# First weight unit in two halves, early loads in another order and on other queues, key and query evictions one engine each, in a two-layer cross-attention block

### What does this kernel compute?

```python
def layer0(x, ctx, own_mask, cross_mask):          # 16 heads of 16, D = 256
    h = layernorm(x, ln1_s, ln1_b)
    q, k, v = split(h @ w_qkv + b_qkv, 3)
    x = x + attention(q, k, v, own_mask) @ w_ao + b_ao
    h = layernorm(x, ln2_s, ln2_b)
    k, v = split(ctx @ w_kv + b_kv, 2)
    x = x + attention(h @ w_q + b_q, k, v, cross_mask) @ w_co + b_co
    return x + gelu(layernorm(x, ln3_s, ln3_b) @ w1 + b1) @ w2 + b2
    # attention: softmax(q k^T / 4 * mask - 10000 (1 - mask)) v

def layer1(x, ctx):                                # 16 heads of 128, twice
    for n in (1, 2):
        h = layernorm(x, lnn_scale, lnn_offset)
        # one key and one value vector (bias_k, bias_v) are appended per head
        x = x + cross_attention(h, ctx, wq, bq, wk, bk, wv, bv, wo, bo, bias_k, bias_v)
    return x + gelu(layernorm(x) @ w_fc1 + b_fc1) @ w_fc2 + b_fc2
```

### What does the change do?

The first unit held the query and key weights of the self-attention. It becomes two units of 512 columns (256 KB), keys first, each used only up to its width; there are now 45 units. The low parts of both halves are made by VectorE instead of GpSimd. `small` and `bv_raw` are issued from ScalarE's queue, and the other early loads from SyncE's in a new order: the context now stands behind three units, ahead of the masks. The bias rows, which were one row in DRAM broadcast to 128 partitions at load, lie 128 times in DRAM; two of the eight rows are loaded first. The store of the layer-1 bias differences to DRAM, from which they are broadcast back, moves from ScalarE's queue to SyncE's. `K0` is taken from PSUM by VectorE alone and `Q0` by ScalarE alone, where each took one part of both; the scores of a part wait for that part alone. The split of the context stands ahead of `Q0` instead of `K0`. The split of the first unit now stands ahead of `z` and thus of the normalisation on VectorE; the addition of the first bias row on GpSimd moves from `turn` to `ctx0`. The first two warm-ups are 10 and 3 transposes instead of 13 and 8.

```diff
+FIRST_ROWS = 2
 ROWS = ("bv01", "bo01", "bv02", "bo02", "b02", "bo11", "bo12", "b12")
...
-    s = norm_steps(0) + [("set_up",), ("K0", SELF), ("Q0", SELF), ("mask",), ("bias_rows",)]
+    s = norm_steps(0) + [("set_up",), ("K0", SELF), ("Q0", SELF), ("bias_rows",), ("mask",), ("bias_keys",)]
     s += narrow_steps(SELF)
...
 SPLITS_BEFORE = {
-    ("z", 0): 2, ("E0", SELF, 0): 2, ("E0", SELF, 1): 1, ("T0", SELF, 1): 1, ("O0", SELF, 1): 1, ("T0", SELF, 3): 1,
+    ("z", 0): 1, ("K0", SELF): 2, ("E0", SELF, 0): 2, ("E0", SELF, 1): 1, ("T0", SELF, 1): 1, ("O0", SELF, 1): 1, ("T0", SELF, 3): 1,
     ("O0", SELF, 3): 2, ("S0", CROSS, 0): 1, ("E0", CROSS, 1): 1, ("T0", CROSS, 3): 1, ("O0", CROSS, 3): 1,
...
 }
-LO_BY_DVE = {("kv", 8), ("w2", 0, 0), ("kv", 9), ("kv", 11), ("qo", 12)}
+LO_BY_DVE = {("self", "k"), ("self", "q"), ("kv", 8), ("w2", 0, 0), ("kv", 9), ("kv", 11), ("qo", 12)}
 SINGLES_BEFORE = {
-    ("split_c",): ("K0", SELF), ("K0", CROSS): ("ctx0", SELF, 1), ("V0", SELF): ("T0", SELF, 0),
+    ("split_c",): ("Q0", SELF), ("K0", CROSS): ("ctx0", SELF, 1), ("V0", SELF): ("T0", SELF, 0),
     ("V0", CROSS): ("S0", CROSS, 0),
...
 WARM_BEFORE = {
-    ("turn", 0): 13, ("K0", SELF): 8, ("turn", 5): 23, ("up", 1, 0): 9,
+    ("turn", 0): 10, ("K0", SELF): 3, ("turn", 5): 23, ("up", 1, 0): 9,
 }
...
-USES = {("self", "qk"): (("K0", SELF), ("Q0", SELF)), ("self", "vo"): (("V0", SELF), ("out0", SELF)),
+USES = {("self", "k"): (("K0", SELF), ("K0", SELF)), ("self", "q"): (("Q0", SELF), ("Q0", SELF)), ("self", "vo"): (("V0", SELF), ("out0", SELF)),
         ("cross", "kv"): (("K0", CROSS), ("V0", CROSS)), ("cross", "qo"): (("Q0", CROSS), ("out0", CROSS))}
...
 UNITS = [st[1] for st in STEPS if st[0] == "split"]
+WIDTHS = {u: UNIT // 2 if u in (("self", "k"), ("self", "q")) else UNIT for u in UNITS}
...
         full = signal("fill_full", FILLS)
-        act_took = signal("act_took", [f for f in FILLS if f[0] in ("K", "Q") or f[0] in ("K0", "Q0") and f[2] == 1])
-        dve_took = signal("dve_took", [f for f in FILLS if f[0] in ("V", "V0") or f[0] in ("K0", "Q0") and f[2] == 0])
+        act_took = signal("act_took", [f for f in FILLS if f[0] in ("K", "Q", "Q0")])
+        dve_took = signal("dve_took", [f for f in FILLS if f[0] in ("V", "V0", "K0")])
         S_full = signal("S_full", SCORES)
...
                     lo_wait(sp, UNITS[n - STAGES])
-                sp.dma_start(stage[n % STAGES][:, :], dram["w_units"][n, :, :]).then_inc(unit_loaded[n % STAGES], DMA)
+                n_w = WIDTHS[UNITS[n]]
+                sp.dma_start(stage[n % STAGES][:, 0:n_w], dram["w_units"][n, :, 0:n_w]).then_inc(unit_loaded[n % STAGES], DMA)
...
-                if chunk == 0:
-                    sp.wait_ge(bv_stored, DMA)
                 if chunk >= 2:
...
             sp.dma_start(x[:, :, :], dram["x"].rearrange("(t p) d -> p t d", p=P)).then_inc(x_loaded, DMA)
-            sp.dma_start(small[:, :], dram["small"]).then_inc(small_loaded, DMA)
             load_unit(0)
             load_unit(1)
-            sp.dma_start(rows[:, 0, :], dram["rows"][0:D].partition_broadcast(P)).then_inc(first_row_loaded, DMA)
+            load_unit(2)
+            sp.dma_start(c_raw[:, :, :], dram["cT"].rearrange("(k p) t -> p k t", p=P)).then_inc(c_loaded, DMA)
             sp.dma_start(masks[:, :], dram["masks"]).then_inc(masks_loaded, DMA)
-            sp.dma_start(c_raw[:, :, :], dram["cT"].rearrange("(k p) t -> p k t", p=P)).then_inc(c_loaded, DMA)
-            load_unit(2)
-            sp.dma_start(bv_raw[:, :, :], dram["bv_xv"]).then_inc(bv_loaded, DMA)
-            sp.dma_start(rows[:, 1:, :].rearrange("p r d -> p (r d)"), dram["rows"][D:].partition_broadcast(P)).then_inc(rows_loaded, DMA)
             load_unit(3)
+            sp.dma_start(rows[:, 0:FIRST_ROWS, :], dram["rows"][:, 0:FIRST_ROWS, :]).then_inc(first_rows_loaded, DMA)
+            load_unit(4)
+            sp.wait_ge(set_up.sem, set_up.after("bv"))
+            sp.dma_start(dram["bv_scratch"].rearrange("(h n) -> h n", n=HD1), bv_raw[:, 0, :]).then_inc(bv_stored, DMA)
+            load_unit(5)
+            sp.wait_ge(bv_stored, DMA)
             load_bias_rows(0)
-            load_unit(4)
-            load_unit(5)
+            load_unit(6)
+            sp.dma_start(rows[:, FIRST_ROWS:, :], dram["rows"][:, FIRST_ROWS:, :]).then_inc(rows_loaded, DMA)
+            load_unit(7)
             load_bias_rows(1)
             chunk = 2
-            for n in range(6, len(UNITS)):
+            for n in range(8, len(UNITS)):
                 load_unit(n)
...
                         pool.tensor_tensor(rstd[:, t:t + 1], rstd[:, t:t + 1], power[:, t:t + 1], ALU.pow).then_inc(rstd_done.sem, 1)
-                elif kind == "turn" and key[0] == 0:
-
-                    pool.wait_ge(rows_loaded, DMA)
+                elif st == ("ctx0", SELF, 0):
+
+                    pool.wait_ge(first_rows_loaded, DMA)
                     pool.wait_ge(z_done.sem, z_done.after(("z", 0, NT - 1)))
...
         def _(act):
+            act.dma_start(small[:, :], dram["small"]).then_inc(small_loaded, DMA)
+            act.dma_start(bv_raw[:, :, :], dram["bv_xv"]).then_inc(bv_loaded, DMA)
+
             def step(st):
                 kind, key = st[0], st[1:]
-                if kind == "bias_rows":
-
-                    act.wait_ge(set_up.sem, set_up.after("bv"))
-                    act.dma_start(dram["bv_scratch"].rearrange("(h n) -> h n", n=HD1), bv_raw[:, 0, :]).then_inc(bv_stored, DMA)
-                elif kind == "split":
+                if kind == "split":
                     u = key[0]
...
                         wait_used(act, UNITS[n - RING])
-                    act.activation(unit(u)[0][:, :], raw(u)[:, :], ACT.Copy).then_inc(unit_hi.sem, 1)
+                    n_w = WIDTHS[u]
+                    act.activation(unit(u)[0][:, 0:n_w], raw(u)[:, 0:n_w], ACT.Copy).then_inc(unit_hi.sem, 1)
                 elif kind == "split_c":
...
                                        scale=col(f"ln{n}_s", p), bias=col(f"ln{n}_b", p)).then_inc(h_hi.sem, 1)
-                elif kind == "K0":
-
-                    act.wait_ge(full.sem, full.after(st + (1,)))
-                    act.wait_ge(set_up.sem, set_up.after("bias masks"))
-                    for i in range(HEAD_GROUPS):
-                        last = act.activation(k0[:, 1, i, :], filled(st + (1,))[:, 0:T], ACT.Identity,
-                                              scale=const("group")[:, i:i + 1], bias=bk_grp[:, key[0] - 1, i:i + 1])
-                    last.then_inc(act_took.sem, 1)
                 elif kind == "Q0":
-                    act.wait_ge(full.sem, full.after(st + (1,)))
-                    for i in range(2):
-                        last = act.activation(q0[:, 1, :, i, :], by_seq(filled(st + (1,))[:, 0:T]), ACT.Identity,
-                                              scale=const("parity")[:, i:i + 1], bias=bq_par[:, key[0] - 1, i:i + 1])
-                    last.then_inc(act_took.sem, 1)
+                    if key[0] == SELF:
+                        act.wait_ge(set_up.sem, set_up.after("bias masks"))
+                    for p in range(KD):
+                        act.wait_ge(full.sem, full.after(st + (p,)))
+                        for i in range(2):
+                            last = act.activation(q0[:, p, :, i, :], by_seq(filled(st + (p,))[:, 0:T]), ACT.Identity,
+                                                  scale=const("parity")[:, i:i + 1], bias=bq_par[:, key[0] - 1, p, i:i + 1])
+                        last.then_inc(act_took.sem, 1)
                 elif kind == "E0":
...
                     dve.wait_ge(small_loaded, DMA)
+                    dve.tensor_tensor(bq_par[:, :, :, :].rearrange("p w k e -> p (w k) e"), col("bq01", 0, 2 * KD).unsqueeze(2).to_broadcast([P, 2 * KD, 2]),
+                                      const("parity").unsqueeze(1).to_broadcast([P, 2 * KD, 2]), ALU.mult).then_inc(set_up.sem, 1)
+                elif kind == "bias_keys":
                     dve.tensor_tensor(bk_rel[:, :], col("bk1", 0, LAYERS * NH), col("xk1", 0, LAYERS * NH), ALU.subtract).then_inc(set_up.sem, 1)
-                    for n in range(2):
-                        dve.tensor_scalar(bq_par[:, n, :], const("parity"), col(f"bq0{n + 1}", 1), None, ALU.mult)
-                        last = dve.tensor_scalar(bk_grp[:, n, :], const("group"), col(f"bk0{n + 1}", 1), None, ALU.mult)
-                    last.then_inc(set_up.sem, 1)
                 elif kind == "split" and key[0] in LO_BY_DVE:
...
                     dve.wait_ge(unit_hi.sem, unit_hi.after(key[0]))
-                    dve.tensor_tensor(lo[:, :], raw(key[0])[:, :], hi[:, :].bitcast(F32), ALU.subtract).then_inc(unit_lo[True].sem, 1)
+                    n_w = WIDTHS[key[0]]
+                    dve.tensor_tensor(lo[:, 0:n_w], raw(key[0])[:, 0:n_w], hi[:, 0:n_w].bitcast(F32), ALU.subtract).then_inc(unit_lo[True].sem, 1)
                 elif kind == "stats" and key[0] == 0:
```

(53 more changed lines are left out.)

### Where does the old version spend its time?

The page is one execution under the profiler, slowest core; times in us unless marked ns, Lnnn a source line. Parts: engine busy times, 40 slices in busy tenths (PEclk is TensorE's granted clock), DMA queues, the critical chain, the costliest instruction groups (busy, mean ns, idle before and its releaser), DMA issues.

```text
span 222.7 us, 4383 instructions; the slowest of 8 cores (219.0 to 222.7 us)
## 1 busy us (share of the span) xinstructions
PE 201.2 (90%) x1709; PEld 189.2 (85%) x1709; DVE 142.3 (64%) x331; ACT 136.7 (61%) x274; POOL 105.6 (47%) x62
## 2 busy tenths in 40 slices
PE   1786986998998998999999999999999999988994
PEld 1674975997987997998898999997999999887993
DVE  3182976458889677899465565618577656547681
ACT  2338239735476836975669867788536988751830
POOL 4355745951404183499504456438950268126400
PEclk9966799699999999999999999999999999999999
DMA  5993899400493235386810623225371232000001
GB/s 114 182 305 131 149 349 274 176 3 0 88 377 103 80 109 191 118 227 195 271 43 1 191 96 113 78 97 188 116 245 38 79 113 79 0 3 0 1 3 47
DMA packets 8437, 27.70 MB, mean 124 GB/s; under 512 B 928, under 2 KB 2144, under 8 KB 8416
## 3 DMA queue, kind: packets, MB, share of 16 engines
q1 hardware_dynamic: 8368, 27.39, 40.8%
q10 hardware_dynamic: 48, 0.02, 0.0%
HBM read 27.13 MB, written 0.28 MB: 123 GB/s over the span
## 4 chain that ended last, share of the span: by engine, by line
PE 61%; DMA 12%; ACT 9%; DVE 7%; POOL 5%; issue 2%; SPq 2%; DVEq 0%; ACTq 0%
PE fill L254 28%; PE acc L254 14%; PE C L993 7%; DMA heads<-in_cT 5%; DMA stage<-in_w_units 5%; POOL ring_lo L471 4%; PE S L972 4%; ACT ring_hi L516 3%; PE C L922 2%; PE fill L930 2%; ACT scores L557 2%; PE PT L982 1%; PE PT L910 1%; DVE z L661 1%; DMA bv_scratch<-bv_raw 1%
## 5 line engine op out<-in xcount | busy, mean ns | idle before, releaser
L471 POOL TENSOR_TENSOR ring_lo<-stage,ring_hi 128x1024 fp32r<-128x1024 f32 x39 | 94.4, 2435 | 91.4 <-ACT ring_hi L516 91.3
L516 ACT ACTIVATE ring_hi<-stage 128x1024 fp32r<-128x1024 f32 x44 | 45.8, 1062 | 11.2 <-DMA stage<-in_w_units 11.1
L254 PE MATMUL fill<-hT_hi,ring_hi 128*128 128x256 f32 x108 | 32.6, 306 | 3.2 <-POOL ring_lo L471 2.5
L254 PE MATMUL fill<-hT_hi,ring_lo 128*128 128x256 f32 x108 | 30.5, 287 | 0.0
L254 PE MATMUL fill<-hT_lo,ring_hi 128*128 128x256 f32 x108 | 29.1, 292 | 0.0
L777 DVE SCALAR_TENSOR_TENSOR ctxT_lo<-C,small_sb,ctxT_hi 128x256 fp32r<-128x256 f32 x32 | 14.0, 479 | 18.9 <-ACT ctxT_hi L595 18.9
L254 PEld LDWEIGHTS fill<-hT_hi,ring_hi 128*128 128x128 f32 x108 | 21.1, 196 | 5.0 <-POOL ring_lo L471 2.7
L574 ACT ACTIVATE kT_early<-fill,bk_rel 128x256 f32<-128x256 f32 x28 | 11.7, 471 | 18.2 <-PE fill L254 18.2
L254 PEld LDWEIGHTS fill<-hT_hi,ring_lo 128*128 128x128 f32 x108 | 21.2, 196 | 0.0
L254 PE MATMUL fill<-ring_hi,c_hi 128*128 128x256 f32 x68 | 20.8, 306 | 0.0
L254 PEld LDWEIGHTS fill<-hT_lo,ring_hi 128*128 128x128 f32 x108 | 20.2, 195 | 0.3
(11 more groups left out here) (109 smaller groups left out, 493.4 us busy)
## 6 DMA issues: line engine op xcount, KB each, us to landing
stage<-in_w_units SPq DMA_DIRECT2D x44, 512.0 KB, 4.3
bv_rel<-bv_scratch SPq DMA_DIRECT2D x4, 512.0 KB, 6.1
rows_sb<-in_rows SPq DMA_DIRECT2D x1, 896.0 KB, 12.8
x_sb<-in_x SPq DMA_DIRECT2D x1, 256.0 KB, 2.7
heads<-in_cT SPq DMA_DIRECT2D x1, 256.0 KB, 11.9
out<-x_sb SPq DMA_DIRECT2D x2, 128.0 KB, 1.8
small_sb<-in_small SPq DMA_DIRECT2D x1, 188.0 KB, 3.7
masks<-in_masks SPq DMA_DIRECT2D x1, 160.0 KB, 10.7
```

The source lines that it names most:

```text
L254: done = pe.matmul(out, weights(a, part), moving(b, part), start=(first and n == 0), stop=(last and n == len(products) - 1))
L471: pool.tensor_tensor(lo[:, :], raw(key[0])[:, :], hi[:, :].bitcast(F32), ALU.subtract).then_inc(unit_lo[False].sem, 1)
L516: act.activation(unit(u)[0][:, :], raw(u)[:, :], ACT.Copy).then_inc(unit_hi.sem, 1)
```

### What were the times without the change?

| | |
|---|---|
| median of 3 runs | 225.39 us (222.96 to 225.46) |
| profiled execution, span of the slowest core (4) | 222.7 us |
| spans of the eight cores | 219.0 to 222.7 us |
| PE busy | 201.2 us, 90% |
| DVE busy | 142.3 us, 64% |
| ACT busy | 136.7 us, 61% |
| POOL busy | 105.6 us, 47% |
| mean granted TensorE clock, core 4 | 0.969 |

### What happened to the run time?

The edit saved 1.4% of the run time.

The kernel changed takes 221.68 us, median of 4 runs (220.84 to 222.77), against 224.29 for the kernel before on the same chip (222.96 to 225.46, 4 runs): a ratio of 0.986 with a 95% interval of 0.9821 to 0.9899. The profiled execution's span is 219.2 on its slowest core (3), where before it was 222.7.

The account below looks back on a forecast made before the run. The prediction took TensorE to bound most of the span, but not the first forty microseconds, where the change acts; 225.4 - 4.3 (scores) - 2.2 (units) + 0.3 (costs) = 219.2 us, between 215.8 and 222.8.

Parts of the forecast that it names:

- Scores 4.3 sooner, counted as 4.3 saved: Opening: first scores start near 14.9 instead of 19.26, and the 4.3 comes off the total.
- Units sooner, 2.2: Behind the opening: fifth and sixth units asked for some 6 sooner; 2.2 saved of 3.5 in two ScalarE waits.
- the landing at 33.35: Third gate of the opening: the fifth unit, asked for after the bias rows' DRAM round trip, lands at 33.35.
- The 0.3 against it: Opening: two 1.27 key evictions in a row on VectorE, shorter warm-up and a store SyncE waits for cost 0.3.
- TensorE's later work starts that much sooner: After the opening: TensorE's work is the same and starts sooner by what was saved; no size of its own.
- The rival that the forecast named: Context lands no sooner than 15.5 and later GpSimd-paced phases give the rest back: 225.5; within 2% had 0.26.
- The context as the gate of the scores: Opening: context landing, its split and one query part on ScalarE set the scores' start, near 14.9.
- the 13 that was put down: Opening: the context, ahead of masks and rows, lands near 13 instead of 15.82.
- The keys' product started at 10.80 and not at 9.5: Opening: with the first split halved, the first keys' product starts near 9.5 instead of 11.97.
- z came at 8.56 instead of 7.5: Opening: VectorE waits for the first unit before normalising, so z moves from 5.07 to about 7.5.

Follow-up runs that it names:

- second measurement: The changed kernel itself, unaltered, measured again beside the kernel before on one chip: ratio 0.9843 (0.9806 to 0.988).
- the scores 2.4 later: Changed kernel with K0 and Q0 again shared by VectorE and ScalarE, scores waiting for all queries, as before: ratio 0.9883 (0.9806 to 0.996).

### Why was the prediction right in its range and wrong in its sum?

The forecast was 219.2, between 215.8 and 222.8; the time measured was 221.68 beside 224.29 for the kernel before, and in a second measurement 222.19 beside 225.98. The range held it and the direction was right, but the gain is 1.4 to 1.6% and not the 2.7% of the sum, and the likelier class (faster by over 2%, given 0.71) did not come.

**The main cause.** The earlier request for the weight units behind the opening gives the whole of the measured gain. In the kernel before, SyncE issued the fifth unit at 21.11, behind a wait of 13.2 for a small store to DRAM, with DMA busy for only 0.20 of 19 to 23. Of that wait 10.1 was ScalarE coming to the store in its own work and 3.1 the store's trip. Asking for two units ahead of that wait in the kernel before, with nothing else changed, gave a ratio of 0.9848 (0.9814 to 0.9883), beside 0.9843 (0.9806 to 0.988) for the whole change on the same chip. All the rest of the change with these units late gave 1.0028 (0.9999 to 1.0058).

**Scores 4.3 sooner, counted as 4.3 saved.** This is the step that failed. The scores did start sooner, by 2.9 on the slowest cores (19.26 to 16.40) and 3.4 at VectorE's first step on the mean core (20.5 to 17.1). But ScalarE takes its instructions in order, and the second exponential of the self-attention stands behind the split of the fifth unit. With the new opening and the units late, ScalarE waited there for 4.0 to 7.9, and the scores' lead of 2.5 on the mean core (20.5 to 18.0) was worth nothing: there the two savings do not add, and the later arrival counts. With the units early and the scores late, all of the gain was there. Why the early scores added nothing to the early units is less clear. Against the kernel with only the two requests moved, the changed kernel asked for these units later, at 16 to 18 and not at 8 to 13, ScalarE waited for units for 5.1 between 19 and 48 and not for 1.4 (means of eight cores), and TensorE's granted clock from 30 to 40 was 0.74 and not 0.99. The forecast had neither of the two.

**Units sooner, 2.2.** The right mechanism at about the right size. The fifth and sixth unit were asked for 5.1 and 4.1 sooner (21.11 to 16.02, 21.58 to 17.45), not some 6. The term was counted as the part of two waits of ScalarE (1.66 and 1.85) not hidden by VectorE. Moving the two requests alone brought 3.75 on the slowest core (225.98 to 222.23) and 1.8 on the mean core span (220.91 to 219.13). The forecast took the landing at 33.35 for that of the fifth unit; it is the sixth's, issued at 21.58, and the fifth was split from 29.99. Nothing in the sum hangs on it.

**The 0.3 against it** (two key evictions in a row on VectorE, the shorter warm-up, a store that SyncE waits for) was not measured by itself. The two evictions do stand in the chain of waits, from 12.85 to 15.41, ahead of that store.

**TensorE's later work starts that much sooner.** This held for what lies behind the add after the first output projection: from there to the end it is 173.0 to 173.5 on every core, before and after. Ahead of it the later work did not keep the lead. The rival that the forecast named, later phases that give the gain back because they are tuned to splits that GpSimd paces, did not come behind the add.

**The context as the gate of the scores.** Wrong gate. It landed at 12.16 (asked for at 2.66, 9.5 to land), sooner than the 13 that was put down, and its split at 12.90 held nobody: ScalarE then waited 1.80 for the queries' product, which TensorE, busy without a gap from 10.80, had not done before. What set the scores was the row of half unit, normalisation, turn, keys' and queries' product. The keys' product started at 10.80 and not at 9.5, since the half unit landed at 7.26 and z came at 8.56 instead of 7.5. Putting the normalisation ahead of that split brought z 1.3 sooner on the mean core and the add after the first output projection 0.1 sooner.

**What remains of the lead.** The lead was 6.7 at the third transpose (37.34 to 30.63) and 3.6 at the add (49.61 to 46.03). In between ScalarE waits 1.16 and 2.43 for units, with DMA at 0.89 to 0.95 of its time and 246 to 320 GB/s from 23 to 40. The Trainium skill, "HBM Reference", in its specifications for TRN2, puts the share of one of two streaming cores at about 358 GB/s; this stretch averages 284, so the trace shows a busy queue below that figure, and not that it is the bound. Loading 1,280 KB of bias rows behind more units took the two waits away, but the add moved by 0.4 to 1.6 only and the ratio of 0.9812 (0.9742 to 0.9882) overlaps that of the change. What stood next in that kernel's way, by its trace, is TensorE at the lower clock: from 30 to 40 it was busy for 8.7 to 9.1 of 10 on every core, at a granted clock of 0.66 to 1.00, and the add came at 42.5 on the core at 1.00, at 44.1 to 44.3 on three at 0.83 and at 44.9 to 45.6 on four at 0.66. An estimate from these rows: the mean clock of 0.77 instead of 0.99 cost about 2, as much as is missing of this kernel's lead over the one with only the two requests moved (2.8 at VectorE's first step on the scores, 0.9 at the add). It rests on the cores of one execution; what lowers the clock there, and what the early scores would bring without it, stays open.

### What carries over to other kernels?

An in-order engine that prepares weights between steps of the critical work turns a late load into a wait of everything behind it. Before shortening the opening, look for the first load request that stands behind a wait which has nothing to do with it; here moving two requests ahead of the wait for a store was worth as much as the whole rewrite. Look also at what the awaited engine does first: most of that wait was not the store. The Trainium skill, "DMA: Bandwidth & Descriptors", in its rules for kernel authors, says to issue a DMA early and wait for it late; the kernel with the two requests moved, at 0.9848, is that rule, measured. Savings upstream and downstream of a common wait are not to be added: find the latest arrival at it for each. And compare the granted clock of the same stretch in both kernels before a lost lead is put down to a wait.

### What did the runs show of the hardware that was not expected?

- With the earlier scores TensorE's low clock lay elsewhere. On the mean core the granted clock was 0.89 from 5 to 19 and 0.98 from 30 to 40 before, and 1.00 and 0.72 after. The warm-ups were cut in the same change; with them as short, but the scores 2.4 later, it was 0.90 from 30 to 40. Which of the two moves it wasn't tried apart.
- Halving the first unit from 512 to 256 KB brought its split forward by 1.4 on the mean core (8.5 to 7.1) in one profile and by 0.4 in another (to 8.1). It started between 7.36 and 9.44 on the eight cores before and between 6.05 and 8.34 in the first profile after. `x`, with `small` beside it from another queue, landed later: VectorE started on it at 4.32 instead of 3.50 on the slowest cores.
- With the order of loads of the kernel before, every core moved only 73 to 129 GB/s from 9 to 12 although DMA was busy for 0.85 of it on the slowest core; the order of the changed kernel gave 262 to 337 there. Reading the bias rows as a broadcast of one row in DRAM, in the changed kernel's order, did not bring the slow stretch back (265 to 339), and it cost nothing in time that could be measured (0.9845). Which load of that stretch is the slow one wasn't tried.
- The split of the first unit, which waits for its landing, starts over 2 apart on the cores of one execution, and what is measured is the slowest of eight cores. The time of the slowest core fell by 3.8 in the second measurement's medians (225.98 to 222.19), the mean core span by 1.8 (220.91 to 219.10). By that mean the two moved requests had first seemed to bring half of the gain (1.2, on another chip); side by side on one chip they brought all of it.
